# Five small moves in a four-layer mixer and expert kernel: offset scratch, input queues, gate activation, table fetch, spreading of gates

**Profiler page.** The page is one execution under the profiler, slowest core; times in us unless marked ns, Lnnn a source line. Parts: engine busy times, 40 slices in busy tenths (PEclk is TensorE's granted clock), DMA queues, the critical chain, the costliest instruction groups (busy, mean ns, idle before and its releaser), DMA issues.

```text
span 775.5 us, 11747 instructions
## 1 busy us (share of the span) xinstructions
PE 682.9 (88%) x4143; PEld 373.2 (48%) x4143; DVE 430.6 (56%) x718; ACT 287.2 (37%) x519; POOL 266.7 (34%) x204
## 2 busy tenths in 40 slices
PE   7963999899998999975589999999839789999996
PEld 3433988443234432343333435323404547888884
DVE  3025999253336543459979955333548464455452
ACT  1116500035661356546530002566280214444440
POOL 4000565110002310249839933000104215666641
PEclk9985999999999999989999998999869789999999
DMA  8488100103330124112000010333000048777734
GB/s 226 122 125 204 69 1 1 55 0 100 87 85 4 38 79 108 52 52 77 19 0 0 1 54 2 97 89 99 1 0 0 24 126 296 237 240 238 233 111 86
DMA packets 45412, 66.71 MB, mean 86 GB/s; under 512 B 12096, under 2 KB 33216, under 8 KB 45360
## 3 DMA queue, kind: packets, MB, share of 16 engines
q1 hardware_dynamic: 38976, 60.83, 28.5%
q0 software_dynamic: 2496, 3.84, 1.5%
q10 hardware_dynamic: 3888, 1.36, 0.8%
HBM read 57.22 MB, written 13.51 MB: 91 GB/s over the span
## 4 chain that ended last, share of the span: by engine, by line
PE 56%; DVE 23%; issue 6%; DMA 6%; POOL 4%; ACT 3%; ACTq 1%; SPq 0%; DVEq 0%; POOLq 0%
PE psall L925 12%; PE psall L931 11%; PE psall L1168 7%; DVE ARENA L1581 5%; PE psall L992 4%; PE psall L1190 4%; DVE ARENA L1613 4%; POOL RSTD L603 2%; POOL ARENA L662 2%; PE psall L1157 2%; PE psall L1123 2%; DVE ARENA L1478 2%; PE psall L1007 2%; PE psall L870 2%; PE psall L884 1%
## 5 line engine op out<-in xcount | busy, mean ns | idle before, releaser
L603 POOL TENSOR_TENSOR RSTD<-VEPS,NEGHALF 128x8 f32<-128x8 f32 x16 | 26.0, 1642 | 216.8 <-DVE VEPS L1244 208.2
L704 ACT ACTIVATE SQ<-psall 128x512 f32<-128x512 f32 x16 | 9.6, 597 | 185.9 <-PE psall L884 185.9
L718 ACT ACTIVATE GELT<-psall,B 128x512 f32<-128x512 f32 x96 | 58.2, 688 | 30.0 <-PE psall L925 29.9
L870 PE MATMUL psall<-CST 128*128 128x512 f32 x136 | 69.2, 655 | 0.0
L925 PE MATMUL psall<-Z,EW 64*128 64x512 f32 x256 | 67.5, 645 | 0.2
L1168 PE MATMUL psall<-ARENA 64*128 64x128 f32 x468 | 62.4, 280 | 1.2 <-DMA ARENA<-w_rows 1.1
L1689 DVE TENSOR_TENSOR ARENA<-ARENA,psall 128x512 f32<-128x512 f32 x39 | 26.8, 688 | 59.5 <-ACT ARENA L852 57.8
L1168 PEld LDWEIGHTS psall<-ARENA 64*128 64x128 f32 x468 | 55.0, 187 | 4.1 <-ACT ARENA L835 1.3
L662 POOL TENSOR_TENSOR ARENA<-ARENA 128x1024 f32<-128x1024 f32 x21 | 50.5, 2403 | 18.3 <-DVE ARENA L1613 17.0
L1613 DVE TENSOR_TENSOR ARENA<-ARENA,psall 128x1024 f32<-128x1024 f32 x48 | 54.4, 1216 | 3.8 <-ACT psall L787 3.8
L687 POOL DMA_INDIRECT GZ<-z_rows,ROWS x39 | 37.8, 969 | 53.8 <-PE psall L1157 27.0
(11 more groups left out here) (252 smaller groups left out, 1262.4 us busy)
## 6 DMA issues: line engine op xcount, KB each, us to landing
ARENA<-w_rows SPq DMA_DIRECT2D x39, 576.0 KB
XC<-gate_scratch SPq DMA_DIRECT2D x24, 256.0 KB, 3.9
HWTT<-gate_scratch SPq DMA_DIRECT2D x18, 256.0 KB, 3.8
EW<-in_experts SPq DMA_DIRECT2D x24, 128.5 KB, 3.6
w_rows<-in_swiglu SPq DMA_DIRECT2D x2, 1536.0 KB
z_rows<-ARENA SPq DMA_DIRECT2D x4, 512.0 KB, 5.5
ARENA<-v_scratch SPq DMA_DIRECT2D x32, 55.0 KB
conv_scratch<-ARENA SPq DMA_DIRECT2D x4, 432.0 KB
```

The costliest lines, as they stand in the source:

```text
L603: pool.tensor_tensor(RSTD[:, gs], VEPS[:, gs], NEGHALF[:, gs], ALU.pow).then_inc(S["ln_rstd"], 1)
L718: act.activation(GEL[u % 8], PS[u % 4][:], ACT.Gelu, bias=B1[:, bass.ds(i * 8 + (m * 16 + (u // 8) * 2 + chunk), 1)]).then_inc(S["gelu_don ...
L870: nc.tensor.matmul(PS[bank][:], IDENT, CST[:, 0:BLK], start=True, stop=True, skip_group_check=True)
```

**Starting point.**

| what | before |
|---|---|
| median of 3 runs | 772.1 us (771.45 to 779.2) |
| profiled execution | 777.5 us, span of the core 775.5 us |
| PE busy | 682.9 us, 88% |
| DVE busy | 430.6 us, 56% |
| ACT busy | 287.2 us, 37% |
| POOL busy | 266.7 us, 34% |
| DMA moved | 66.71 MB, 45,412 packets, 12,096 of them under 512 B |
| chain that ended last | PE 56%, DVE 23%, issue 6%, DMA 6% |

**Computes.**

```python
# first mixer: offsets and weights of 9 taps a head, by a 3x3 convolution
offsets = _conv2d(x, off_w, off_b)
aw = jax.nn.sigmoid(_conv2d(x, attn_w, attn_b))
off = offsets.reshape(N, HEADS, K2, 2, Ho, Wo_sp)
# each pixel of each head samples v bilinearly at 9 places, weighted by aw, and sums them
...
# expert part of layers 0 and 2 (layer 1 is alike, with its own norm)
gate_logits = xf @ Wg + bg
top_w, top_i = jax.lax.top_k(gate_logits, 2)
top_w = jax.nn.softmax(top_w, axis=-1)
w_dense = jnp.sum(jax.nn.one_hot(top_i, E, dtype=xf.dtype) * top_w[..., None], axis=1)
out = jnp.zeros_like(xf)
for e in range(E):
    h = jax.nn.gelu(xf @ W1[e] + b1[e], approximate=False)
    out = out + w_dense[:, e:e + 1] * (h @ W2[e] + b2[e])
```

**Patch.** Convolution results are stored as the places of `OFF` (head, half image, channel of the head, pixel), in 32 DMAs instead of 4, so that a partition of `OFF` is one run in DRAM; SyncE waits for `OFF` before it goes on. The second half of `x` is issued by ScalarE's queue, and a third warm-up matmul is added. In the three dense expert layers the two gates are (1 - t)/2 and (1 + t)/2 with t = tanh(d/2), d the second logit less the first, placed behind the first two Gelus; a one-element Gelu stands ahead of them. On TensorE the two idle turns go, `gates` moves behind the second block's `hidden` matmuls, and `gate_rows` behind `project`. Layer 3 keeps its exponential.

```diff
@@ block.sync
-            for hf in range(HALVES):
-                sp.dma_start(half(X, hf).rearrange("c (n p) -> c n p", p=PIX), xv[hf]).then_inc(S["x_loaded"], 16)
+            sp.dma_start(half(X, 0).rearrange("c (n p) -> c n p", p=PIX), xv[0]).then_inc(S["x_loaded"], 16)
...
+            IMGS = BLK // HPIX
             for ch in range(2):
                 for b in range(NB):
-                    sp.wait_ge(S["co_done"], 4 * ch + 2 * (b + 1))
-                    sp.dma_start(conv_d[ch * CCH:(ch + 1) * CCH, :].rearrange("c (h x) -> c h x", h=HALVES)[:, :, b * BLK:(b + 1) * BLK],
-                                 CO[:, ch, :].rearrange("c (h x) -> c h x", h=HALVES)[:, :, b * BLK:(b + 1) * BLK]).then_inc(
-                                     S["co_stored"], 16)
-                sp.wait_ge(S["co_stored"], 32 * (ch + 1))
+                    for hf in range(HALVES):
+                        q = hf * NB + b
+                        sp.wait_ge(S["co_done"], 4 * ch + 2 * b + hf + 1)
+                        for h in range(HEADS // 2):
+                            sp.dma_start(dram(conv_d, ((ch * HEADS // 2 + h) * 16 + q * IMGS) * RAW_PER_HEAD * HPIX,
+                                              [[HPIX, RAW_PER_HEAD], [RAW_PER_HEAD * HPIX, IMGS], [1, HPIX]]),
+                                         CO[h * RAW_PER_HEAD:(h + 1) * RAW_PER_HEAD, ch, q * BLK:(q + 1) * BLK].rearrange(
+                                             "r (i x) -> r i x", x=HPIX)).then_inc(S["co_stored"], 16)
+                sp.wait_ge(S["co_stored"], 256 * (ch + 1))
                 for h in range(ch * HEADS // 2, (ch + 1) * HEADS // 2):
-                    sp.dma_start(OFF[16 * h:16 * h + 16],
-                                 dram(conv_d, h * RAW_PER_HEAD * N_IMG * PIX,
-                                      [[HPIX, 16], [N_IMG * PIX, RAW_PER_HEAD], [1, HPIX]])).then_inc(S["off_loaded"], 16)
-
+                    sp.dma_start(OFF[16 * h:16 * h + 16].rearrange("p r x -> p (r x)"),
+                                 dram(conv_d, h * 16 * RAW_PER_HEAD * HPIX,
+                                      [[RAW_PER_HEAD * HPIX, 16], [1, RAW_PER_HEAD * HPIX]])).then_inc(S["off_loaded"], 16)
+
+            sp.wait_ge(S["off_loaded"], 16 * HEADS)
             sp.wait_ge(S["far_known"], 1)
@@ block.scalar
-            def route(m):
-                act.wait_ge(S["exp_in"], m + 1)
-                act.activation(RS[:, 5, :], RS[:, 4, :], ACT.Exp).then_inc(S["exp_done"], 1)
...
             def experts(m):
...
+                act.activation(WARM[:, m:m + 1], CST[0:1, 0:1], ACT.Gelu)
+                for u in range(32):
+                    if u == 2:
+                        act.wait_ge(S["exp_in"], m + 1)
+                        act.activation(RS[:, 5, :], RS[:, 4, :], ACT.Tanh, scale=0.5).then_inc(S["exp_done"], 1)
+                    gelu(0, u)
+                with act.Fori(1, E // 4) as i:
                     for u in range(32):
...
+                        gelu(i, u)
+
+            xv = d["x"].rearrange("(h n) c p -> h c n p", h=HALVES)
+            act.dma_start(half(X, 1).rearrange("c (n p) -> c n p", p=PIX), xv[1]).then_inc(S["x_loaded"], 16)
             act.dma_start(CST[:], d["cst"][:, 0:int(C_END)]).then_inc(S["const_loaded"], 16)
@@ block.tensor
                     pe.wait_ge(S["setup_done"], 2)
-                    for _ in range(2):
+                    for _ in range(3):
                         nc.tensor.matmul(PS[7][:], KVQ[:, 0:P], KVQ[:, 0:BLK], start=True, stop=True, skip_group_check=True)
...
                                 if not end:
                                     hidden(e ^ b, 1 - b, chunk)
+                            if first and e == 0 and b == 0:
+                                gates(m)
                             if b == 0:
                                 pe.wait_ge(S[f"w2_loaded{e}"], i * 16 + 16 * (m * E // 2 + 1))
                             pe.wait_ge(S["y_used"], i * 4 + (16 * m + 2 * e + b + 1))
+                            project(e, b)
                             if first and e == 0:
                                 pe.wait_ge(S["wts_ready"], 2 * m + b + 1)
                                 gate_rows(b)
-                            project(e, b)
...
                 hidden(0, 0, 0)
                 hidden(0, 0, 1)
-                idle_turns(2, 7)
-                gates(m)
                 pair(0, True, False)
@@ block.vector, route(m), layers 0 to 2
-                    ch.link(dve.tensor_scalar(RS[:, DEN, :], RS[:, EX, :], 1.0, None, ALU.add))
-                ch.link(dve.reciprocal(RS[:, G1, :], RS[:, DEN, :]))
-                ch.link(dve.tensor_tensor(RS[:, G2_, :], RS[:, EX, :], RS[:, G1, :], ALU.mult))
+                    ch.mark(dve.tensor_scalar(RS[:, G1, :], RS[:, EX, :], -0.5, 0.5, ALU.mult, ALU.add))
+                    ch.link(dve.tensor_scalar(RS[:, G2_, :], RS[:, EX, :], 0.5, 0.5, ALU.mult, ALU.add))
```

More of the change, by code:

```diff
@@ L186, in program @@
         GATE = sb("GATE", [P, GT * E])
+        WARM = sb("WARM", [1, 3])
         WTS = sb("WTS", [2 * E, COLS])
@@ L704, in layernorm, with gelu @@
                     act.activation(blk(SQ, b), PS[b][:], ACT.Square).then_inc(S["ln_sq"], 1)
-            def route(m):
-                act.wait_ge(S["exp_in"], m + 1)
-                act.activation(RS[:, 5, :], RS[:, 4, :], ACT.Exp).then_inc(S["exp_done"], 1)
-                if m == 3:
-                    act.activation(RL[:, 1, :], RL[:, 1, :], ACT.Exp).then_inc(S["exp_all"], 1)
-            def experts(m):
-                with act.Fori(0, E // 4) as i:
-                    for u in range(32):
[L715 to L720, removed]
+            def experts(m):
+                def gelu(i, u):
+                    chunk = (u // 2) % HCH
+                    act.wait_ge(S["h_ready"], i * 32 + (64 * m + u + 1))
+                    act.sem_inc(S["act_gate"], 1)
+                    act.activation(GEL[u % 8], PS[u % 4][:], ACT.Gelu,
+                                   bias=B1[:, bass.ds(i * 8 + (m * 16 + (u // 8) * 2 + chunk), 1)]).then_inc(S["gelu_done"], 1)
+                act.activation(WARM[:, m:m + 1], CST[0:1, 0:1], ACT.Gelu)
[5 more added lines that the diff above has]
+                with act.Fori(1, E // 4) as i:
+                    for u in range(32):
+                        gelu(i, u)
+            xv = d["x"].rearrange("(h n) c p -> h c n p", h=HALVES)
+            act.dma_start(half(X, 1).rearrange("c (n p) -> c n p", p=PIX), xv[1]).then_inc(S["x_loaded"], 16)
             act.dma_start(CST[:], d["cst"][:, 0:int(C_END)]).then_inc(S["const_loaded"], 16)
@@ L748, in _ @@
             layernorm(1)
-            route(0)
             experts(0)
@@ L752, in _ @@
             layernorm(3)
-            route(1)
             experts(1)
@@ L791, in _ @@
             layernorm(5)
-            route(2)
             experts(2)
@@ L823, in _ @@
                                ACT.Copy).then_inc(S["zt_copied"], 1)
-            route(3)
+            act.wait_ge(S["exp_in"], 4)
+            act.activation(RS[:, 5, :], RS[:, 4, :], ACT.Exp).then_inc(S["exp_done"], 1)
+            act.activation(RL[:, 1, :], RL[:, 1, :], ACT.Exp).then_inc(S["exp_all"], 1)
             act.wait_ge(S["ohi_ready"], 1)
@@ L1358, in route @@
                     ch.link(dve.tensor_tensor(RS[:, DEN, :], RS[:, EX, :], RS[:, SUM, :], ALU.add))
-                else:
-                    ch.link(dve.tensor_scalar(RS[:, DEN, :], RS[:, EX, :], 1.0, None, ALU.add))
-                ch.link(dve.reciprocal(RS[:, G1, :], RS[:, DEN, :]))
-                ch.link(dve.tensor_tensor(RS[:, G2_, :], RS[:, EX, :], RS[:, G1, :], ALU.mult))
+                    ch.link(dve.reciprocal(RS[:, G1, :], RS[:, DEN, :]))
+                    ch.link(dve.tensor_tensor(RS[:, G2_, :], RS[:, EX, :], RS[:, G1, :], ALU.mult))
+                else:
+                    ch.mark(dve.tensor_scalar(RS[:, G1, :], RS[:, EX, :], -0.5, 0.5, ALU.mult, ALU.add))
+                    ch.link(dve.tensor_scalar(RS[:, G2_, :], RS[:, EX, :], 0.5, 0.5, ALU.mult, ALU.add))
                 if m == 3:
```

**Estimate beforehand.** It took the chain that sets the end as the bound: the offsets' round trip before VectorE-bound sampling, and three expert-layer starts. 2 + 5.7 + 0.3 = 8.0 us turned 772.1 into 764.1; predicted 764, range 760 to 769.

**Effect.** New time over old: 0.9887, so faster.

| | before | after |
|---|---|---|
| median | 776.08 us (9 runs) | 766.38 us (764.1 to 769.45, 9 runs) |
| ratio, 95% interval | | 0.9887 [0.9861, 0.9913] |
| profiled execution: time, span | 777.5, 775.5 us | 764.1, 762.2 us |
| granted TensorE clock in it, mean | 0.941 | 0.954 |

The 772.1 us of before were the median of the first three of these nine runs. The kernel is faster by 1.13%; of 776.08 us that is 8.8 us, by the interval 6.8 to 10.8 (the two medians alone are 9.7 us apart). The two profiled spans differ by more, 13.3 us, but the one of after had the better clock. At one mean clock, 0.941, one run of the kernel after had a span of 767.3 us, and the profiled one of before has 775.5: 8.2 us. The clock is given as a share: 1.00 is 2.4 GHz, and 0.50 is its lower level, 1.2 GHz.

A forecast was written before the change was run, and what follows sets the result against it.

The forecast's parts named there:

- The start of the expert layers: Three dense expert layers: second hidden pair replaces TensorE's idle turns, projection directly follows transposes; saves 1.9 us a layer, 5.7 in three.
- The offsets' round trip: Offsets stored to DRAM and loaded back before sampling: new layout puts them near 63.5 instead of 65.54, 2 us gained.
- The step that failed: Offsets' load: one long run per partition instead of 512-byte pieces, about 5 us from first issue to landing, not 10.6.
- The sum itself: SyncE free of window loads at 34.66; at 0.55 us, two rounds of 16 stores, 4 loads, 2.3 us landing: near 63.5.
- The input: Kernel start: two queues hurry x by less than 0.7 us, which the third warm-up matmul may take back; 0.3 us.
- The way to the other side: Store issues of 0.7 us land offsets 3 us later; Tanh's own table adds two 1.28 us loads a layer; about 775 us.

**Why the prediction was right.**

The prediction was 764 us, a gain of 8.0; 766.38 was measured, a gain of 8.8, by the interval 6.8 to 10.8. Its main step carried the result. It missed the size of one transfer and left out two smaller gains, and that the sum still came out near is in part luck.

- **The start of the expert layers (1.9 us a layer, 5.7 in three): right, and the main cause.** With the expert part of the change alone the kernel took 766.42 us, ratio 0.9895 to before, as good as the whole change (0.9887); with the rest alone it was 774.19, ratio 0.9994. From the first hidden matmul to the third hidden group, layers 0 to 2 took 11.5 us before and 9.3 to 9.4 after, and 9.6 to 10.1 in the two other profiles with the same expert part. The reason was the one given: TensorE's fill-in turns and its wait for the gates are replaced by the second hidden pair, which can run there because the Gelu table is loaded before and ScalarE frees the banks early. It does not free all of them in time: with the expert part alone TensorE still waited 0.3 to 1.5 us a layer for Gelus, in layer 1 mostly for those that stand behind the tanh, which itself waited 0.72 us for VectorE's top-2. Neither side does it alone. With tanh and the early table but the old order the starts took 11.1 to 11.2 us (ratio 0.9937). So 0.3 us of a layer's gain is the shorter way to the gates, which the prediction had at nothing, and the order gave 1.8 us a layer in the profile of after and about 1.3 in the two others, for the 1.9 forecast. With the new order but Exp and its table loads in the old place they took 13.2 to 14.4 us and the kernel was slower than before, ratio 1.0068: TensorE idled 2.2 to 3.9 us and then ran most of the pair at the halved clock.
- **A term that was left out.** The Gelu table was loaded again at each turn of ScalarE's loop, 1.28 us, and held the hidden group there up. With the first turn unrolled behind a one-element Gelu that load is gone (which of the two removed it was not tried apart): from the third hidden group to the next layer norm a layer took 55.91 us in place of 56.34 to 56.36, 1.3 us in all. It took 55.91 under TensorE's old order too, and 56.34 with the new order and the old exponential, so this is ScalarE's gain.
- **The offsets' round trip (2 us, start of sampling near 63.5): about half of it came, and the start was near by luck.** Sampling began at 63.8 us, before at 65.5, but 0.66 of that was an earlier first matmul on `x`. Behind that matmul it began after 58.3 us in both profiles with the old scratch, and after 56.9 to 57.3 in the five with the new scratch and its four loads a chunk: 1.0 to 1.4 us. The step that failed is "about 5 us from first issue to landing in place of 10.6": to the start of sampling it took 8.8. Long runs alone do not make this load fast; the limit that fits the measurements is its destination, 16 partitions at a time. Loaded into 64 partitions by one DMA, the same runs took 1.07 us in place of 1.76 and sampling began at 59.75. On the other side a store issue cost 0.41 us and not the 0.55 assumed, 2.3 us less in the first round of 16, so SyncE no longer set the pace alone: the last stores wait for the convolution's last copies, which end at 49.1 us. The sum itself is not clean: 34.66 and 32 stores, 4 loads, 2.3 us of landing and 5 of load give about 61.5, and near 63.5 only if both rounds have a landing. What of it reached the end of the kernel is not clear of the noise: with the new scratch and the new input alone the ratio was 0.9994 [0.9963, 1.0025].
- **The input (0.3 us): not measured.** The first matmul on `x` started 0.66 us earlier than in the profile of before. But with the input set back it started at 6.70 us in one profile and at 7.24 in the other, and with the input on two queues between 6.34 and 6.84 in six.
- **The way to the other side** (costlier store issues and a table of its own for tanh, 775 us) did not come: no table load stands between tanh and the Gelus around it, and a store issue cost 0.41 us, not 0.7.
- **The clock is not the cause.** The profiled spans differ by 13.3 us at mean clocks of 0.941 and 0.954, but at 0.941 the spans are 775.5 and 767.3. The runs of the expert part alone had the same mean clock as those of before beside them, 0.949, and were faster by 1.05%.

The parts do not add up closer than the runs allow: the traces of before and after give 6.4 us for the starts of the layers, 1.3 for the loop and 1.7 for offsets and input, 9.4 in all, the runs 8.8 ± 2. Putting the spreading alone back ahead of the projection was not run; its share of the gain stays open.

**What to carry to other kernels.**

When an engine fills a wait with matmuls of no use, look for real work whose only obstacle is another engine's late start, and move both: the order pays only when the other engine's first result comes early enough, and moving TensorE's order without ScalarE's part made this kernel slower (ratio 1.0068). Price a transfer by what its destination can take at once, not only by the length of its runs; here one DMA into 64 partitions shortened the offsets' load from 8.8 to 6.7 us, where the new layout had only brought it from 10.65 to 8.8. A loop body can carry a table load that straight code does not have: look for it at the first activation of each turn.

**What the runs showed of the hardware that was not expected.**

- Runs of 13,824 bytes loaded into 16 partitions a DMA took 1.76 us each on their queue, and the rate was 104 to 118 GB/s past the first stretch; into 64 partitions the same runs took 1.07 us, at 207 to 228 GB/s.
- Waits of 2 to 3.9 us on TensorE were followed by a halved clock for most of the hidden pair behind them, while the clock in the wait itself still read 0.88 to 1.00: the pair took 3.2 to 3.8 us in place of 1.99. Two matmuls of no use in the wait kept it at 2.28. Behind a wait of 1.76 us, in another run, the pair took 1.99.
- The same first hidden pair finds the clock at 0.5 or at full in different runs and layers. In the old order a layer's start stayed at 11.5 us with either. In the new order it moved between 9.3 and 10.1 us, and not by the clock alone: with a first pair at the full clock it took 9.3 us in one layer and 9.6 in another, where the tanh waited longer for VectorE.
